# Graph attention in 16 batches: the row maxima's transposes on VectorE's 32x32 blocks instead of TensorE, laid into q's extra row by four transfers

## The edit

VectorE takes over the transposes. For each group it rounds the maxima to the matmul's number format by a `max` of the tile with itself, written into the first 16 columns of a 128 x 32 tile, and then transposes that tile in blocks of 32 x 32. The maxima thus come out in four blocks of 32 partitions, of which 16 hold data, so that four transfers with runs of 128 bytes lay them into row 96 of `q_pack`, where one with runs of 512 bytes did before. Row 96 of `k_pack` is -1 now, which replaces the factor of -1. TensorE's transpose and ScalarE's copy are gone, and with them their place in the order of the two PSUM banks `ps_short`. VectorE's job stands after position 15 for the first group, and after position -1, before the denominators' `turn`, for the second.

```diff
-EXTRA = [(0, "den", 1, 0, -1), (1, "pv", 0, 0, 0), (1, "max_t", 1, 0, 0), (1, "x_t", 0, 0, 2), (2, "pv", 0, 1, 0),
...
+EXTRA = [(0, "den", 1, 0, -1), (1, "pv", 0, 0, 0), (1, "x_t", 0, 0, 2), (2, "pv", 0, 1, 0), (4, "out", 0, 0, -1),
...
-SCALAR_EXTRA = [(0, "evac", 1, -1), (1, "max_t", 1, 0), (2, "x_t", 0, 2), (9, "x_t", 1, 2), (11, "evac", 0, 0),
...
+SCALAR_EXTRA = [(0, "evac", 1, -1), (2, "x_t", 0, 2), (9, "x_t", 1, 2), (11, "evac", 0, 0), (12, "qk", 0, 2),
...
-VECTOR_EXTRA = [(0, "turn", 1, -1), (1, "invert", 1, -1), (1, "spread", 1, -1), (2, "x_t", 0, 2), (8, "out", 0, -1),
...
+VECTOR_EXTRA = [(-1, "max_t", 1, 0), (0, "turn", 1, -1), (1, "invert", 1, -1), (1, "spread", 1, -1),
+                (2, "x_t", 0, 2), (8, "out", 0, -1), (8, "stats", 0, -1), (9, "out", 1, -1), (9, "x_t", 1, 2),
+                (10, "stats", 1, -1), (12, "mask", 0, 2), (12, "mask", 1, 2), (13, "mean", 0, -1), (13, "qk", 0, 2),
+                (15, "max_t", 0, 1), (15, "shift", 0, -1), (15, "qk", 1, 2), (17, "turn", 0, 0),
...
-        row_max = [sb(f"row_max{p}", [P, G, HG, NT], F32) for p in range(2)]
-        neg_max = [sb(f"neg_max{g}", [HG * NT, P], F32R) for g in range(G)]
+        row_max = [sb(f"row_max{g}", [P, HG * NT], F32) for g in range(G)]
+        max_rounded = [sb(f"max_rounded{g}", [P, DK], F32R) for g in range(G)]
+        max_t = [sb(f"max_t{g}", [P, DK], F32) for g in range(G)]
...
-                wait_apart(sp, max_copied, b.count(2, g + 1), sp_passed)
-                sp.dma_start(q_pack[b.parity][ROWS:ROWS + 1, g * HG:(g + 1) * HG, :].bitcast(F32),
-                             neg_max[g][:, :].bitcast(F32)).then_inc(max_laid[b.parity][g], 16)
+                wait_apart(sp, max_turned, b.count(2, g + 1), sp_passed)
+                row = q_pack[b.parity][ROWS:ROWS + 1, g * HG:(g + 1) * HG, :].bitcast(F32)
+                for q in range(P // DK):
+                    sp.dma_start(row.rearrange("o h (t q r) -> o q (h t) r", q=P // DK, r=DK)[:, q, :, :],
+                                 max_t[g][q * DK:q * DK + HG * NT, :]).then_inc(max_laid[b.parity][g], 16)
...
-                    wait(pe, max_laid[b.parity][g], b.count_of_parity(16, 16))
+                    wait(pe, max_laid[b.parity][g], b.count_of_parity(64, 64))
...
-            def max_transposed(b, g, _, bank):
-                wait(pe, max_done, b.count(TILES, NT * HG * (g + 1)))
-                pe.transpose(bank[0:HG * NT, 0:P], row_max[b.parity][:, g, :, :].rearrange("p h t -> p (h t)"),
-                             ident[:, :]).then_inc(max_t_ready, 1)
...
-            def copy_max(b, g, bank):
-                act.wait_ge(max_t_ready, b.count(2, g + 1))
-                wait(act, max_laid[b.plus(-1).parity][g], b.plus(-1).count_of_parity(16, 16) if b.off else 0)
-                act.mul(neg_max[g][:, :], bank[0:HG * NT, 0:P], -1.0).then_inc(max_copied, 1)
...
+            for row in max_rounded:
+                dve.memset(row[:, :].bitcast(F32), 0.0).then_inc(zeroed_max, 1)
...
                 if n == 0:
-                    wait(dve, max_t_ready, b.count(2, -2))
                     dve.wait_ge(mask_made, b.count(NT, NT))
+                if n % (NT * HG) == 0:
+                    wait(dve, max_turned, b.count(2, g - 1))
...
+            def turn_max(b, g):
+                if b.off:
+                    dve.wait_ge(max_laid[b.plus(-1).parity][g], b.plus(-1).count_of_parity(64, 64))
+                wait_apart(dve, max_done, b.count(TILES, NT * HG * (g + 1)), dve_passed)
+                wait(dve, max_turned, b.count(2, g - 1))
+                if b.off == 0:
+                    dve.wait_ge(zeroed_max, G)
+                row = row_max[g][:, :]
+                dve.tensor_tensor(max_rounded[g][:, 0:HG * NT], row, row, ALU.max).then_inc(max_was_rounded, 1)
+                dve.wait_ge(max_was_rounded, b.count(2, g + 1))
+                dve.transpose(max_t[g][:, :], max_rounded[g][:, :].bitcast(F32)).then_inc(max_turned, 1)
...
-                pool.memset(k_pack[p][ROWS:P, :, :].bitcast(F32), 1.0).then_inc(ones_row_made, 1)
+                pool.memset(k_pack[p][ROWS:P, :, :].bitcast(F32), -1.0).then_inc(ones_row_made, 1)
```

More of the change, by code:

```diff
@@ L121 @@
 SYNC_JOBS_END = [("max", 1, -1), ("residual", 0, -1), ("store", 0, -2), ("store", 0, -1)]
-EXTRA = [(0, "den", 1, 0, -1), (1, "pv", 0, 0, 0), (1, "max_t", 1, 0, 0), (1, "x_t", 0, 0, 2), (2, "pv", 0, 1, 0),
-         (4, "out", 0, 0, -1), (7, "out", 0, 1, -1), (8, "out", 1, 0, -1), (8, "out", 1, 1, -1), (8, "x_t", 1, 0, 2),
[4 rows of a table removed]
+EXTRA = [(0, "den", 1, 0, -1), (1, "pv", 0, 0, 0), (1, "x_t", 0, 0, 2), (2, "pv", 0, 1, 0), (4, "out", 0, 0, -1),
+         (7, "out", 0, 1, -1), (8, "out", 1, 0, -1), (8, "out", 1, 1, -1), (8, "x_t", 1, 0, 2), (10, "pv", 0, 2, 0),
[4 rows of a table added]
 EXTRA_FIRST = [(1, "x_t", 0, 0, 2), (8, "x_t", 1, 0, 2), (11, "qk", 0, 0, 2), (12, "qk", 0, 1, 2),
@@ L136 @@
                 (-1, "v", 1, 0, 1), (-1, "v", 1, 1, 1), (11, "qk", 0, 0, 2), (12, "qk", 0, 1, 2),
[2 rows of a table removed]
[L140 to L144, removed]
[2 rows of a table added]
@@ L146 @@
+EXTRA_LAST = [(-1, "den", 1, 0, -1), (1, "pv", 0, 0, 0), (2, "pv", 0, 1, 0), (4, "out", 0, 0, -1),
+              (7, "out", 0, 1, -1), (8, "out", 1, 0, -1), (9, "pv", 0, 2, 0), (10, "out", 1, 1, -1),
+              (11, "pv", 0, 3, 0), (15, "pv", 1, 0, 0), (17, "den", 0, 0, 0), (18, "pv", 1, 1, 0),
+              (23, "pv", 1, 2, 0), (23, "pv", 1, 3, 0), (24, "out_first", 0, 0, 0), (24, "out_first", 1, 0, 0),
+              (30, "den", 1, 0, 0)]
 EXTRA_END = [(2, "out", 0, 0, -1), (12, "out", 0, 1, -1), (19, "out", 1, 0, -1), (26, "out", 1, 1, -1)]
@@ L148 @@
 SHORT = [(job, part, rel) for _, job, part, piece, rel in EXTRA if job != "pv" and piece == 0]
-SCALAR_EXTRA = [(0, "evac", 1, -1), (1, "max_t", 1, 0), (2, "x_t", 0, 2), (9, "x_t", 1, 2), (11, "evac", 0, 0),
-                (12, "qk", 0, 2), (14, "qk", 1, 2), (17, "rows", 0, -1), (17, "max_t", 0, 1), (20, "v", 0, 1),
-                (23, "rows", 1, -1), (23, "rows", 2, -1), (24, "v", 1, 1), (28, "rows", 3, -1), (28, "qk", 2, 2),
-                (31, "qk", 3, 2)]
+SCALAR_EXTRA = [(0, "evac", 1, -1), (2, "x_t", 0, 2), (9, "x_t", 1, 2), (11, "evac", 0, 0), (12, "qk", 0, 2),
+                (14, "qk", 1, 2), (17, "rows", 0, -1), (20, "v", 0, 1), (23, "rows", 1, -1), (23, "rows", 2, -1),
+                (24, "v", 1, 1), (28, "rows", 3, -1), (28, "qk", 2, 2), (31, "qk", 3, 2)]
@@ L155 @@
 SCALAR_EXTRA_FIRST = [(2, "x_t", 0, 2), (9, "x_t", 1, 2), (12, "qk", 0, 2), (14, "qk", 1, 2)]
 SCALAR_EXTRA_SECOND = [(-1, "x_t", 0, 2), (-1, "x_t", 1, 2), (-1, "v", 0, 1), (-1, "v", 1, 1), (0, "qk", 2, 1),
[L158 to L162, removed]
+                       (2, "qk", 3, 1), (12, "qk", 0, 2), (14, "qk", 1, 2), (28, "qk", 2, 2), (31, "qk", 3, 2)]
@@ L164 @@
+SCALAR_EXTRA_LAST = [(-1, "evac", 1, -1), (12, "evac", 0, 0), (21, "rows", 0, -1), (25, "rows", 1, -1),
+                     (28, "rows", 2, -1), (29, "rows", 3, -1)]
 SCALAR_EXTRA_END = [(0, "evac", 1, -1), (9, "rows", 0, -1)]
@@ L174 @@
 GPSIMD_EXTRA_END = [(19, "rstd", 0, -1)]
-VECTOR_EXTRA = [(0, "turn", 1, -1), (1, "invert", 1, -1), (1, "spread", 1, -1), (2, "x_t", 0, 2), (8, "out", 0, -1),
[L177 to L180, removed]
+VECTOR_EXTRA = [(-1, "max_t", 1, 0), (0, "turn", 1, -1), (1, "invert", 1, -1), (1, "spread", 1, -1),
+                (2, "x_t", 0, 2), (8, "out", 0, -1), (8, "stats", 0, -1), (9, "out", 1, -1), (9, "x_t", 1, 2),
+                (10, "stats", 1, -1), (12, "mask", 0, 2), (12, "mask", 1, 2), (13, "mean", 0, -1), (13, "qk", 0, 2),
+                (15, "max_t", 0, 1), (15, "shift", 0, -1), (15, "qk", 1, 2), (17, "turn", 0, 0),
+                (17, "invert", 0, 0), (18, "spread", 0, 0), (21, "mask", 2, 2), (25, "mask", 3, 2), (31, "qk", 2, 2),
+                (31, "qk", 3, 2)]
 VECTOR_EXTRA_FIRST = [(2, "x_t", 0, 2), (9, "x_t", 1, 2), (12, "mask", 0, 2), (12, "mask", 1, 2), (13, "qk", 0, 2),
@@ L185 @@
 VECTOR_EXTRA_SECOND = [(-1, "x_t", 0, 2), (-1, "x_t", 1, 2), (0, "qk", 2, 1), (2, "qk", 3, 1), (12, "mask", 0, 2),
[L186 to L192, removed]
+                       (12, "mask", 1, 2), (13, "qk", 0, 2), (15, "max_t", 0, 1), (15, "qk", 1, 2),
+                       (21, "mask", 2, 2), (25, "mask", 3, 2), (31, "qk", 2, 2), (31, "qk", 3, 2)]
+VECTOR_EXTRA_LAST = [(-1, "max_t", 1, 0), (-1, "turn", 1, -1), (1, "invert", 1, -1), (1, "spread", 1, -1),
+                     (8, "out", 0, -1), (8, "stats", 0, -1), (9, "out", 1, -1), (11, "stats", 1, -1),
+                     (16, "turn", 0, 0), (16, "mean", 0, -1), (18, "shift", 0, -1), (20, "invert", 0, 0),
+                     (26, "spread", 0, 0), (26, "attn", 0, 0)]
 VECTOR_EXTRA_END = [(-1, "turn", 1, -1), (2, "invert", 1, -1), (7, "spread", 1, -1), (7, "attn", 1, -1),
@@ L277, in graph_attention @@
         qk_ready = sem("qk_ready")
-        max_t_ready = sem("max_t_ready")
         v_ready = sem("v_ready")
```

(20 more changed lines are left out.)

## The computation

```python
q = heads(x @ Wq); k = heads(x @ Wk); v = heads(x @ Wv)
scores = jnp.einsum('bhnd,bhmd->bhnm', q, k) / sqrt_dk
scores = jnp.where(adj.astype(bool)[:, None], scores, -jnp.inf)
attn = jax.nn.softmax(scores, axis=-1)
out = jnp.einsum('bhnm,bhmd->bhnd', attn, v)
out = out.transpose(0, 2, 1, 3).reshape(b, n, d)
x = _layernorm(x + jax.nn.relu(out) @ Wo, axis=-1)
```

## Baseline

| | |
|---|---|
| median of 3 runs | 727.28 us (727.01 to 727.44) |
| the profiled execution | 728.76 us, span of its instructions 727.0 us |
| granted TensorE clock, mean | 0.979 of full speed |
| TensorE matmuls busy | 692.6 us, 95% |
| VectorE busy | 579.4 us, 80% |
| ScalarE busy | 588.2 us, 81% |
| GpSimd busy | 517.7 us, 71% |

### Profiler output for the unedited kernel

How to read it: one execution, slowest core, us unless ns; L and a number is a source line. 1 busy time by engine, 2 the same in 40 slices (tenths; PEclk the granted TensorE clock), 3 DMA queues, 4 the chain that set the end, 5 groups by cost and what they waited for, 6 DMA issues and landing times.

```text
span 727.0 us, 12502 instructions
## 1 busy us (share of the span) xinstructions
PE 692.6 (95%) x3636; PEld 406.6 (56%) x3696; DVE 579.4 (80%) x1498; ACT 588.2 (81%) x1137; POOL 517.7 (71%) x416
## 2 busy tenths in 40 slices
PE   7799999999999999999999999999999999999994
PEld 6455556556655655665565566556555655645442
DVE  4678788788888978887897888889788888978664
ACT  3149888979798897979889797988979798898852
POOL 4008887878788687878878787886878788788600
PEclk9669999999999999999999999999999999999998
DMA  8777664666658466675855566684566758545101
GB/s 239 159 167 126 138 167 111 171 119 163 150 124 210 111 172 118 169 147 123 215 112 168 117 159 157 121 214 111 168 119 163 151 124 215 110 119 81 59 30 58
DMA packets 98947, 102.80 MB, mean 141 GB/s; under 512 B 40000, under 2 KB 66112, under 8 KB 98880
## 3 DMA queue, kind: packets, MB, share of 16 engines
q1 hardware_dynamic: 97792, 100.95, 59.6%
q10 hardware_dynamic: 1088, 1.05, 0.4%
HBM read 34.60 MB, written 8.39 MB: 59 GB/s over the span
## 4 chain that ended last, share of the span: by engine, by line
PE 80%; DVE 7%; ACT 5%; issue 5%; DMA 1%; SPq 0%; POOLq 0%; POOL 0%; DVEq 0%; ACTq 0%
PE ps_st L509 17%; PE ps_s L490 17%; PE ps_pv L525 16%; PE ps_short L565 9%; PE ps_short L606 7%; PE ps_short L578 6%; DVE ps_s L751 5%; PE ps_short L544 4%; ACT probs_t L658 2%; PE ps_short L554 2%; PE ps_st L513 2%; ACT ps_st L668 1%; DVE lo_q L765 1%; PE ps_short L585 1%; DMA k_pack<-lo_k 1%
## 5 line engine op out<-in xcount | busy, mean ns | idle before, releaser
L751 DVE CUSTOM_DVE_ANT_0 ps_s<-ps_s,mask 128x512 f32<-128x512 f32 x512 | 352.0, 698 | 106.5 <-PE ps_s L490 102.2
L658 ACT ACTIVATE probs_t<-ps_st 128x512 f32<-128x512 f32 x512 | 303.6, 600 | 85.2 <-PE ps_st L509 77.9
L888 POOL TENSOR_TENSOR probs_sum<-probs_sum,probs_t 128x512 f32<-128x512 f32 x240 | 305.8, 1305 | 12.4 <-ACT probs_t L658 8.0
L490 PE MATMUL ps_s<-k_pack,q_pack 96*128 96x512 f32 x512 | 232.2, 455 | 11.0 <-DVE row_max L751 8.9
L509 PE MATMUL ps_st<-q_pack,k_pack 97*128 97x512 f32 x512 | 224.2, 441 | 2.9 <-ACT ps_st L668 2.5
L668 ACT CAST ps_st<-mask_t 128x512 f32<-128x512 bf16 x368 | 219.8, 597 | 2.4 <-ACT probs_t L658 0.4
L888 POOL TENSOR_TENSOR probs_sum<-probs_t 128x512 f32<-128x512 f32 x120 | 150.1, 1280 | 91.1 <-ACT probs_t L658 91.1
L509 PEld LDWEIGHTS ps_st<-q_pack,k_pack 97*128 97x128 f32 x512 | 96.9, 190 | 103.7 <-issue 46.6
L525 PE MATMUL ps_pv<-probs_t,v_sb 128*32 128x512 f32 x1024 | 130.1, 601 | 1.1 <-ACT attn_t L700 1.1
L490 PEld LDWEIGHTS ps_s<-k_pack,q_pack 96*128 96x128 f32 x512 | 100.7, 197 | 34.7 <-DVE row_max L751 21.2
L894 POOL TENSOR_TENSOR rstd<-var_eps,minus_half 128x4 f32<-128x4 f32 x16 | 16.3, 1018 | 79.0 <-DVE var_eps L830 79.0
(11 more groups left out here) (106 smaller groups left out, 733.7 us busy)
## 6 DMA issues: line engine op xcount, KB each, us to landing
adj_in<-in_adj SPq DMA_DIRECT2D x32, 512.0 KB, 4.3
q_pack<-hi_q SPq DMA_DIRECT2D x64, 256.0 KB, 4.1
k_pack<-hi_k SPq DMA_DIRECT2D x64, 256.0 KB, 5.5
q_pack<-lo_q SPq DMA_DIRECT2D x32, 256.0 KB, 3.7
k_pack<-lo_k SPq DMA_DIRECT2D x32, 256.0 KB, 5.9
x_in<-in_x SPq DMA_DIRECT2D x30, 256.0 KB, 3.1
y<-in_x SPq DMA_DIRECT2D x15, 512.0 KB, 3.9
out<-y SPq DMA_DIRECT2D x15, 512.0 KB, 3.4
```

The lines of the kernel that those rows point to most:

```text
L490: pe.matmul(ps_s[n % 2][:, :], q_pack[b.parity][0:ROWS, g * HG + i, t * P:(t + 1) * P], k_pack[b.parity][0:ROWS, g * HG + i, :], start=Tru ...
L658: act.activation(probs_t[:, slot_of(g, t), i, :], ps_st[n % ST_BANKS][:, :], ACT.Exp, scale=SCALE).then_inc(probs_ready, 1)
L751: dve.tensor_tensor_reduce(ps_s[n % 2][:, :], ps_s[n % 2][:, :], mask[b.parity][:, t, :], 1.0, -3.0e38, ALU.add, ALU.max, row_max[b.parity ...
L888: ins = pool.tensor_tensor(probs_sum[g][:, i, :], so_far[:, i, :], probs_t[:, slot_of(g, t), i, :], ALU.add)
```

## Forecast, written ahead of the run

TensorE, busy 95% of the span, was taken as the bound. The second group loses 6.8 us, its transpose saving lost in that wait; the first saves 3.4 us: +3.4 us, 730.7 us, range 721.5 to 736.

## Measured

New time over old: 1.0199, so slower.

The changed kernel takes 742.79 us (median of 6 runs, 741.0 to 743.02) against 727.22 us for the kernel before beside it: ratio 1.0199, 95% interval 1.0176 to 1.0221. It is 15.6 us slower, where 3.4 us were forecast and the range ended at 736.

The account below looks back on a forecast made before the run.

Parts of the forecast that it names:

- TensorE's two transposes a batch are worth at most 6.7 us.: On TensorE, each removed transpose had held the next matmul back by 0.21 us; over 32 groups at most 6.7 us.
- The rounding would be dear, as `shift` is, and with the transpose cost about 1.2 us a group.: On VectorE, per group: shift takes 1.13 us for 128x4 elements, the transpose an estimated 0.15 us; charged about 1.2 us.
- The reason given, two SBUF inputs,: On VectorE, the rounding has two SBUF inputs like shift, which seemed to sit out a GpSimd sum of 1.25 us.
- In the second group, 0.45 us of the 1.2 would come through a chain to TensorE.: VectorE's inv_t, GpSimd's attn_t, then the output projection, with some 0.2 us of room: 6.8 us lost in 15 batches.
- Nothing so tight follows the first group, and 3.4 us stay saved there.: After the first group's rounding no tight chain was seen, so TensorE keeps 16 x 0.21 = 3.4 us.
- The four transfers end in time.: Four transfers at 0.59 us of issue, from 395.79 on, end later than one but were thought to be in time.

## Afterwards

### Why the prediction was wrong

The cause of the slowdown is VectorE's rounding. On 128x16 elements it takes 0.17 us where nothing holds it, but in the changed kernel it takes 0.83 us (median) and up to 1.08 us, because it stands still until the GpSimd sum under way, 1.25 us long, has ended. Shown by two runs: with the rounding left out the kernel took 722.03 us instead of 742.79, and with GpSimd's sums cut to 0.32 us the rounding fell to 0.17 us and the change turned from 15.6 us slower to 5.7 us faster (718.56 against 724.24 us, each with short sums). The forecast had this wait, and the chain by which it delays the second group; it went wrong by taking the first group's share of it for free.

A position below is one of the 32 matmuls into `ps_s` in a period (the work of one batch), counted from the start of the second group's denominators; 13 whole periods of each trace are compared.

- *TensorE's two transposes a batch are worth at most 6.7 us.* Right in the sum: with the rounding alone taken out, the rest of the change made the kernel 5.9 us faster than the one before. It was the 0.21 us by which a transpose held the next matmul back that told this, not its duration of 0.28 us, which would have given 9.0 us. That one price fits both places is in part luck: of the 0.37 us a period that this kernel was ahead at position 18, only 0.06 us had come by position 2, behind the second group's transpose.
- *The rounding would be dear, as `shift` is, and with the transpose cost about 1.2 us a group.* Right: the two take 1.07 us (422.88 to 423.95) and 1.29 us (400.70 to 401.99). The Trainium skill has the rule in "SBUF — State Buffer", section "Who interferes with whom": a VectorE instruction with two SBUF inputs contends with a GpSimd instruction that reads SBUF, over a pair of ports that is an exclusive lock. The trace agrees: 30 of the 32 roundings start during a sum and end 0.03 to 0.04 us after the end of one.
- *The reason given, two SBUF inputs, was too narrow.* The rounding written with one input took 0.82 us (median) and the kernel 742.46 us. The same section of the Trainium skill lists `tensor_scalar` among the operations that can take the shared pair of ports too; this run agrees. The trace of the kernel before had it already: its mask operation on VectorE, a `tensor_scalar` with one SBUF input, took 1.54 to 1.57 us in 11 of 64 cases, where the median is 0.42 us. VectorE's transposes, at 0.21 us each with GpSimd busy or not, never waited.
- *In the second group, 0.45 us of the 1.2 would come through a chain to TensorE.* The chain was right: `inv_t` came later, GpSimd's `attn_t` waited for it, the output projection waited 0.37 us for `attn_t`, and a period lost 0.72 us between positions 4 and 5. The size was short. `inv_t` ended 5.36 us after the start of the second group's denominators (399.59 to 404.95), where before it had ended after 3.61 us (391.81 to 395.42), so 1.75 us later and not 1.2 us. The rounding and its transpose are 1.29 us of it, and VectorE's step of making k ahead of them (`lo_k`) itself came 0.4 us later: it waited 0.56 us for ScalarE.
- *Nothing so tight follows the first group, and 3.4 us stay saved there.* This is the step that failed. The first group's rounding stands just before `shift`, which is held by GpSimd as well. Each sat out a sum (0.82 and 1.06 us), one after the other, where before `shift` alone did (1.13 us). `lo_k` and the next maxima came later, and TensorE waited at positions 18 to 20 until VectorE had read the `ps_s` banks. The weight loads of TensorE in the changed kernel show it:

```profile
426.25 0.19 PEld L493 LDWEIGHTS ps_s<-k_pack,q_pack 96*128 96x128 f32 x1 [0.39 <-DVE row_max L746]
...
426.90 0.19 PEld L493 LDWEIGHTS ps_s<-k_pack,q_pack 96*128 96x128 f32 x1 [0.35 <-DVE row_max L746]
...
428.42 0.19 PEld L493 LDWEIGHTS ps_s<-k_pack,q_pack 96*128 96x128 f32 x1 [0.39 <-DVE row_max L746]
```

  Instead of gaining 0.21 us a period there, TensorE lost 0.54 us between positions 17 and 22, the missing transpose included. Over the 13 whole periods that is a miss of 13 x 0.75 = 9.8 us, nearly the whole gap between the forecast +3.4 us and the +14.0 us between the two profiled executions (727.0 and 741.0 us). The other misses, 0.27 us a period too little for the second group above and 0.29 us won by the two shifts below, nearly cancel.
- *The four transfers end in time.* Right: the kernel before, with its one transfer cut into four, took 727.74 us against 727.9, though they occupy the queue for 2.48 us where one took 0.59.
- Two further shifts of opposite sign were not forecast, and they belong together. In most periods of the kernel before, the last mask operation on VectorE was held for 1.55 us; in the changed kernel it takes 0.47 us, and TensorE gets 0.62 us back at position 28. In the next period TensorE then meets ScalarE's copy of the attention at position 2 and waits 0.38 us for it (0.33 us lost). Three of the 13 periods of the kernel before go the same way with no rounding in it: there the mask operation takes 0.42 us, the step to position 28 is 0.62 us shorter, and the next period has that wait. Of the kernel before, a free mask operation, the wait that follows it, and a held mask operation; then the one of the changed kernel:

```profile
258.12 0.42 DVE L774 TENSOR_SCALAR mask<-adj_in 128x512 bf16<-128x512 int32 x1
...
266.49 1.06 PE L525 MATMUL ps_pv<-probs_t,v_sb 128*32 128x512 f32 x8 [0.38 <-ACT attn_t L700]
...
427.31 1.54 DVE L774 TENSOR_SCALAR mask<-adj_in 128x512 bf16<-128x512 int32 x1
```

```profile
436.77 0.47 DVE L781 TENSOR_SCALAR mask<-adj_in 128x512 bf16<-128x512 int32 x1
```

  The wait for the copy is also there, 13 times and 5.0 us in all, in the kernel before with short sums, where the mask operation is not held in any of these periods. So it does not need the rounding; it follows the mask operation that is not held. No run changes the mask operation by itself.

### What to carry to other kernels

Before work is moved to VectorE, look at what GpSimd does in that stretch: a tiny operation from SBUF to SBUF, with one input or two, can cost as much as the rest of the GpSimd instruction under way, and two of them in a row can each cost one. Price an added operation by neighbours of its kind at that place, not by a cheap one elsewhere that runs while GpSimd idles, and follow what stands behind it at every place where it is put, not only on the chain that looks tightest. The part of such a change that costs nothing is worth keeping: here the transposes on VectorE and the four transfers gave 5.9 us once the rounding was out of the way (the maxima were then laid unrounded).

### What the runs showed of the hardware that was not expected

A VectorE operation with a single SBUF input, 128x16 elements read at every second element, waits for GpSimd just as one with two does (0.82 us median, 1.09 us at most, against 0.17 us when free). The transposes of 32x32 blocks from SBUF to SBUF do not (0.211 us median and 0.213 us at most in the same stretches), nor does the subtraction of an SBUF tile from a PSUM bank (0.68 to 0.69 us for 128x512 elements throughout the timeline shown). By "VectorE: DVE Perf Modes" of the Trainium skill, section "Mode 2×_2P — use both read ports for one tensor", such a one-input operation can use both read ports on one tensor if source and destination are in SBUF and their outermost dimension has an even count, as the 16 columns here. That agrees with the wait of the one-input rounding (0.82 us median); which mode it ran in no run here shows.
